# Attention layer: row maxima and output groups transposed by DMA in place of TensorE

## The chip, the cores and the metric

The kernel runs on one core of a Trainium2 chip. The core has TensorE (matrix products, into PSUM banks), VectorE, ScalarE and GpSimd, and the SyncE (SP) sequencer, which here only issues DMAs; ScalarE issues some too. The metric is the device time of one execution in microseconds (us). Each engine runs its own list of instructions in order; they are tied to each other by semaphores alone, all of them written by hand.

## The reference

```python
x  = L0_attn_x                                 # (2, 1024, 1024) f32
xn = layernorm(x)
q, k, v = xn @ wq, xn @ wk, xn @ wv            # 32 heads of 32
q, k = rotary(q), rotary(k)
scores = q k^T / sqrt(32), causal mask, softmax
attn = (softmax(scores) @ v) @ wo
ffn  = xn @ dequantize(W_q, scale, zero)^T     # 4-bit groups of 64
out  = x + attn + ffn
```

All products are made in f16 with both operands split into a high and a low part, so that a product is three matmuls.

## The kernel before, in words

There are three stages. The first normalises x, transposes it into `xnT_h` and `xnT_l`, and makes v of batch 0. The second (functions `qk_*`) has 32 steps, called n there too: TensorE makes a product of 512 tokens for q or k (48 matmuls, L1081 to L1083), VectorE multiplies by the tables (`rotate`, L957 to L960), GpSimd adds (L888, L889), ScalarE and VectorE split the result (L920, L937), and ScalarE issues its stores to DRAM (`chunk_out`, L757). In between VectorE unpacks the 4-bit weights in four blocks (`unpack`, L969 to L983, at n = 2, 5, 8, 11; each block two halves of four operations on 128x1024) and splits weights in 16 jobs (L1012). In the last steps score segments of the first two pairs are made already.

The third stage is the attention loop (`attn_*`): 64 iterations, one for each pair of batch and head. In iteration n TensorE makes, in nine units u = 0 to 8 (`unit`, L1431), the transposed scores of pair n; the plain score segments (L706) of pair n+2, twelve of them, from which VectorE takes the row maxima (`seg_max`, L723 and L726); the product with v of pair n-1 (`pv`, L1459 and L1460); and one piece of a projection (`piece`, L223 to L225). The segments use three banks: segment cnt waits until maximum cnt-3 has been taken. ScalarE takes exponentials of each unit into `p32` (L1286) and rounds them to f16, `p_h` (L1293); VectorE rounds the last 1152 columns (`high`, L1355, a CAST); GpSimd makes the residue `p_l` in six operations per pair (`low`, L1212), the last two of which wait for L1355. `p32` is single, so the exponentials of pair n+1 wait for the residues of pair n.

The row maxima: VectorE reduces them to `row_max` (L731) at the end of iteration n-2 for pair n. In the next iteration TensorE transposes them after unit 2 (`transpose_max`, L713), ScalarE writes the high part from PSUM (`copy_rows`, L745), VectorE the low part (`rows_low`, L737), and SP copies both into two rows of `q_st` (`max_rows`, L1096), so that the matmul subtracts the maximum. Unit 0 of the next iteration waits for these two DMAs.

The output groups: every four pairs fill a group of 128 columns, normalised in `o32`. At n%4 = 2 ScalarE writes `o_h` (L1258), at n%4 = 3 GpSimd writes `o_l` (L1228). TensorE transposes `o_h` at n%4 = 3 and `o_l` at n%4 = 0, each in eight blocks (`transpose_group`, L1468), and ScalarE copies each result out of the bank (`group_out`, L1270). Groups 0 to 9 go through `oT_s` to DRAM (`o_scr`), as the place of their transposes in `xnT` is still in use, and are loaded back (`load_oT`) at n = 39 to 42 (one DMA of 1 MB each) and at n = 48, 49 (512 KB each); groups 10 to 15 go straight into `xnT`. Piece 48, at n = 46, is the first that reads them.

SP's order in an iteration n is: load q and k of pair n+3 (four DMAs, `load_qk`), v of pair n+2, an addend, at some n a part of a weight slot or `load_oT`, then `max_rows` of pair n+1, the store of a piece, and the store of a group. Between the stages lies the hand-over: the last steps of `qk_*`, with the row maxima of pairs 0 and 1, the first exponentials (with a table load on ScalarE, L1286) and the first loads of SP's loop.

## Time and profile before

| | |
|---|---|
| median of 3 runs | 1330.09 us (1328.39 to 1330.99) |
| profiled execution, its own time | 1328.53 us |
| its span | 1326.7 us |
| mean granted clock of TensorE | 0.997 |
| TensorE busy | 1278.7 us (96%) |
| weight loads of TensorE | 706.7 us (53%) |
| VectorE busy | 997.7 us (75%) |
| ScalarE busy | 782.9 us (59%) |
| GpSimd busy | 800.4 us (60%) |
| chain that ended last | TensorE 62%, VectorE 19%, ScalarE 8%, issue 5% |

The profile is of one execution; times in its rows are microseconds from the span's start unless marked ns. Busy time of TensorE is modelled from pipelined matmuls, so the distance from one start to the next tells what a matmul costs: 0.22 us for 512 columns, though its row says 0.38. The attention loop begins at 485.9 us (its first unit) and its last unit is at 1247.4 us.

### The profile page before, as it was taken

The page shows a single profiled execution, that of the slowest core. Times are in us where ns is not written, and L with a number is a line of the kernel's source. Part 1 is how long each engine was busy: PE and PEld are TensorE (multiplying, and loading weights), DVE is VectorE, ACT ScalarE, POOL GpSimd, SP SyncE. Part 2 cuts the span into 40 slices and gives each one's busy share as a digit, 9 for nine tenths or more (in the row PEclk, how much of TensorE's full clock was granted, in tenths as well). Part 3 has the DMA queues.
Part 4 walks back from the last instruction along what each step waited for, and adds up shares of the span by engine and source line. Part 5 has one row for each costly group of instructions (what it writes and reads, how often), then busy time and mean ns, then how long its engine had stood idle before and what let it go on. Part 6 is the DMA issues. An engine that isn't in the chain of part 4 may idle for free.

```text
span 1326.7 us, 29140 instructions
## 1 busy us (share of the span) xinstructions
PE 1278.7 (96%) x10944; PEld 706.7 (53%) x10944; DVE 997.7 (75%) x2270; ACT 782.9 (59%) x1327; POOL 800.4 (60%) x552
## 2 busy tenths in 40 slices
PE   3999999999998999999999999999999999999998
PEld 1454444444443445666666666666666666666543
DVE  7897488875565777888888888888888888888221
ACT  4646111112222147888888888888888888887600
POOL 0000124223333228898999899899899999989700
PEclk9999999999999999999999999999999999999999
DMA  7555956524555446567744333343463352331141
GB/s 291 207 173 124 241 172 208 174 79 148 193 158 168 134 106 76 74 95 117 105 138 129 101 102 97 121 143 98 138 207 91 120 167 91 97 90 54 63 147 54
DMA packets 149130, 175.44 MB, mean 132 GB/s; under 512 B 46080, under 2 KB 103424, under 8 KB 148992
## 3 DMA queue, kind: packets, MB, share of 16 engines
q1 hardware_dynamic: 132128, 157.33, 43.2%
q10 hardware_dynamic: 16864, 16.26, 3.8%
q8 instruction: 88, 1.44, 0.5%
q14 instruction: 50, 0.41, 0.1%
HBM read 113.38 MB, written 59.90 MB: 131 GB/s over the span
## 4 chain that ended last, share of the span: by engine, by line
PE 62%; DVE 19%; ACT 8%; issue 5%; ACTq 3%; DMA 1%; SPq 1%; POOL 0%; POOLq 0%; DVEq 0%
PE bank L223 8%; PE bank L224 8%; PE bank L225 8%; PE bank L1431 8%; PE bank L706 7%; PE bank L1459 5%; PE bank L1460 5%; PE bank L1081 4%; PE bank L1082 4%; PE bank L1083 4%; DVE arena L937 3%; ACTq L757 3%; DVE arena L726 2%; ACT arena L1286 2%; DVE arena L1355 1%
## 5 line engine op out<-in xcount | busy, mean ns | idle before, releaser
L1212 POOL TENSOR_TENSOR arena<-arena 128x768 f16<-128x768 f32 x384 | 621.5, 1648 | 83.8 <-DVE arena L1355 72.9
L1286 ACT ACTIVATE arena<-bank 128x512 f32<-128x512 f32 x448 | 263.3, 588 | 78.9 <-PE bank L1431 78.5
L723 DVE CUSTOM_DVE_ANT_0 bank<-bank,arena 128x128 f32<-128x128 f32 (+3 forms) x512 | 242.8, 500 | 85.6 <-PE bank L706 85.4
L1293 ACT ACTIVATE arena<-arena 128x768 f16<-128x768 f32 (+1 forms) x320 | 248.4, 776 | 6.1
L223 PE MATMUL bank<-wslot,xnT_h 128*128 128x512 f16 x640 | 243.0, 380 | 2.1 <-ACT xnT_l L1270 1.2
L225 PE MATMUL bank<-wslot,xnT_l 128*128 128x512 f16 x640 | 242.0, 378 | 0.0
L224 PE MATMUL bank<-wslot,xnT_h 128*128 128x512 f16 x640 | 241.8, 378 | 0.0
L1431 PE MATMUL bank<-arena 98*128 98x128 f16 (+3 forms) x1152 | 221.3, 273 | 5.7 <-DMA arena<-arena 3.4
L706 PE MATMUL bank<-arena 96*128 96x512 f16 (+3 forms) x768 | 220.8, 327 | 1.5 <-DVE arena L726 0.3
L888 POOL TENSOR_TENSOR arena<-arena 128x512 f32<-128x512 f32 x32 | 52.4, 1637 | 248.3 <-DVE arena L960 248.2
L1081 PE MATMUL bank<-xnT_h,arena 128*128 128x512 f16 x512 | 194.8, 380 | 6.1 <-DVE arena L1058 3.7
L1082 PE MATMUL bank<-xnT_l,arena 128*128 128x512 f16 x512 | 194.8, 380 | 0.0
L1083 PE MATMUL bank<-xnT_h,arena 128*128 128x512 f16 x512 | 194.6, 380 | 0.0
L726 DVE TENSOR_REDUCE arena<-bank 128x1 f32<-128x512 f32 x256 | 169.6, 682 | 26.1 <-PE bank L706 26.1
L1459 PEld LDWEIGHTS bank<-arena 128*128 128x128 f16 x2304 | 160.4, 96 | 30.3
L1460 PE MATMUL bank<-arena 128*128 128x65 f16 x2304 | 176.2, 192 | 0.0
L1459 PE MATMUL bank<-arena 128*128 128x65 f16 x2304 | 175.8, 194 | 0.0
L1460 PEld LDWEIGHTS bank<-arena 128*128 128x128 f16 x2304 | 151.5, 98 | 30.2
L1431 PEld LDWEIGHTS bank<-arena 98*128 98x128 f16 x1152 | 90.9, 97 | 71.4 <-ACT arena L1286 21.4
L920 ACT ACTIVATE arena<-arena 128x512 f16<-128x512 f32 x64 | 36.9, 619 | 118.7 <-issue 72.9
L1286 ACT ACTIVATE arena<-arena 128x512 f32<-128x512 f32 x128 | 79.6, 622 | 41.7 <-DVE arena L1348 41.7
L225 PEld LDWEIGHTS bank<-wslot,xnT_l 128*128 128x128 f16 x640 | 61.5, 96 | 77.0 <-issue 0.3
(114 smaller groups left out, 1711.0 us busy)
## 6 DMA issues: line engine op xcount, KB each, us to landing
arena<-v_scr SPq DMA_DIRECT2D x64, 130.0 KB, 2.6
arena<-in_L_attn_x SPq DMA_DIRECT2D x16, 512.0 KB, 8.0
q_scr<-arena ACTq DMA_DIRECT2D x64, 128.0 KB
w_scr<-arena SPq DMA_DIRECT2D x32, 256.0 KB, 2.2
arena<-q_scr SPq DMA_DIRECT2D x64, 128.0 KB, 2.5
arena<-k_scr SPq DMA_DIRECT2D x64, 128.0 KB, 2.5
wslot<-w_scr SPq DMA_DIRECT2D x16, 512.0 KB, 4.3
arena<-in_L_attn_x SPq DMA_DIRECT2D x32, 256.0 KB, 3.2
```

The source lines that it names most:

```text
L223: pe.matmul(acc[:], xnT_h[:, c, at], w_h, start=(c == 0), stop=False)
L224: pe.matmul(acc[:], xnT_h[:, c, at], w_l, start=False, stop=False)
L225: ins = pe.matmul(acc[:], xnT_l[:, c, at], w_h, start=False, stop=(c == IC - 1))
L706: pe.matmul(segment_bank(cnt)[:, 0:w], q_st[0:KR, k, t * P:(t + 1) * P], k_st[0:KR, k, k0:k0 + w], start=True, stop=True).then_inc(s_a, 1)
L1081: pe.matmul(acc[:], qk_wh[:, w, c, ab], hi, start=(c == 0), stop=False)
L1082: pe.matmul(acc[:], qk_wh[:, w, c, ab], lo, start=False, stop=False)
L1212: nc.gpsimd.tensor_tensor(p_l[:, n % 2, cs], p32[:, cs], p_h[:, n % 2, cs], ALU.subtract).then_inc(s_lop, 1)
L1286: act.activation(p32[:, 512 * u:512 * u + 512], src, ACT.Exp, scale=scale).then_inc(s_exp, 1)
L1293: act.activation(p_h[:, n % 2, at:end], p32[:, at:end], ACT.Copy).then_inc(s_hi, 1)
L1431: ins = pe.matmul(acc[:, col:col + tiles * P], k_st[0:KR + 2, k, kt * P:(kt + 1) * P], q_st[0:KR + 2, k, t * P:(t + tiles) * P], start=Tru ...
L1459: pe.matmul(acc, p_h[:, n % 2, at:at + P], v, start=(kt == 0), stop=False)
L1460: ins = pe.matmul(acc, p_l[:, n % 2, at:at + P], v, start=False, stop=(kt == t))
```

## The change

- Row maxima: `row_max` is split into a high part (ScalarE, `rows_high`, at the head of an iteration) and a low part (VectorE, `rows_low`, after the first maximum and ahead of `high`, both operands in SBUF), side by side in `m_cols`. SP then transposes the 128x128 tile with one DMA (`turn_rows`, first in its iteration) into `m_rows`, and `max_rows` copies the rows from there. `transpose_max`, `ident32` and TensorE's waits for them are gone.
- Output groups 0 to 13 (`BY_PE = 14`) are moved by SP: groups 0 to 9 stored untransposed, one DMA for each half, and transposed when they are loaded back (one DMA for each group and half, four per iteration at n = 39 to 42, two at n = 48 and 49); groups 10 to 13 transposed from SBUF into `xnT` by one DMA for each half. Groups 14 and 15 stay as they were.
- `unpack` is done in halves: n = 2 and 3, 5 and 6, 8 and 9, 10 and 11.
- The stores of step n = 30 of `qk_*` are issued by SP, not ScalarE; an exponential of one element at n = 2 loads the table early.

```diff
-        UNPACK_AT = {2: 0, 5: 1, 8: 2, 11: 3}
+        UNPACK_AT = {2: (0, 0), 3: (0, 1), 5: (1, 0), 6: (1, 1), 8: (2, 0), 9: (2, 1), 10: (3, 0), 11: (3, 1)}
...
-        def transpose_max(pe, n):
-            wait(pe, s_mr, n + 1)
-            wait(pe, s_c[1], n - 2)
-            pe.transpose(turn[1][0:QT, 0:P], row_max, ident32).then_inc(s_mt, 1)
...
         def rows_low(dve, n):
             wait(dve, s_mth, n + 1)
-            nc.vector.scalar_tensor_tensor(mT_l[:, n % 2], turn[1][0:QT, 0:P], -MAX_SCALE, mT_h[:, n % 2],
+            nc.vector.scalar_tensor_tensor(m_cols[:, n % 2, QT:2 * QT], row_max, -MAX_SCALE, m_cols[:, n % 2, 0:QT],
                                            ALU.mult, ALU.subtract).then_inc(s_mtl, 1)
+        def rows_high(act, n):
+            wait(act, s_mr, n + 1)
+            wait(act, s_mt[n % 2], 16 * (n // 2))
+            act.activation(m_cols[:, n % 2, 0:QT], row_max, ACT.Copy, scale=-MAX_SCALE).then_inc(s_mth, 1)
...
+                if n == 2:
+                    act.activation(sd[:, 0, 0:1], ve[:, 0, 0:1], ACT.Exp)
...
-                if n < NGRP * CH - 1:
+                if n < NGRP * CH - 2:
...
-                if n == CONST_AT:
-                    nc.vector.tensor_copy(ident32, ident[:]).then_inc(s_i32, 1)
...
+            def turn_rows(n):
+                wait(sp, s_mth, n + 1)
+                wait(sp, s_mtl, n + 1)
+                if n >= 2:
+                    wait(sp, s_mrow[(n - 2) % 4], 32 * ((n - 2) // 4 + 1))
+                sp.dma_start_transpose(m_rows[:, n % 2, :].unsqueeze(1), m_cols[:, n % 2, :]).then_inc(s_mt[n % 2], 16)
+
             def max_rows(n):
+                wait(sp, s_mt[n % 2], 16 * (n // 2 + 1))
...
+            def load_oT(r, g):
+                c, t0 = g % 8, S * (g // 8)
+                sp.dma_start_transpose(xnT[r][:, c, t0:t0 + S].rearrange("p (t s) -> p t s", s=P),
+                                       o_scr[g, r]).then_inc(s_oTl[g // 8], 16)
+
+            def move_group(g, r):
+                src = (o_h, o_l)[r]
+                wait(sp, (s_oh, s_ol)[r], g + 1)
+                if g < 10:
+                    sp.dma_start(o_scr[g, r], src).then_inc(s_om[r], 16)
+                else:
+                    wait(sp, s_f, FIRST_O)
+                    sp.dma_start_transpose(xnT[r][:, g - 8, S:2 * S].rearrange("p (t s) -> p t s", s=P),
+                                           src).then_inc(s_om[r], 16)
...
             for n in range(PAIRS):
+                if n + 1 < PAIRS:
+                    turn_rows(n + 1)
                 if n + 3 < PAIRS:
                     load_qk(sp, n + 3)
...
                 if 39 <= n < 43:
                     wait(sp, s_f, 40)
-                    wait(sp, s_ow, 16 * 8)
-                    load_oT((n - 39) // 2, 4 * ((n - 39) % 2), 4, 0)
+                    for r in range(2):
+                        wait(sp, s_om[r], 16 * 8)
+                        for g in range(2 * (n - 39), 2 * (n - 39) + 2):
+                            load_oT(r, g)
...
                 maxima(0, 1)
+                if n + 1 < PAIRS:
+                    rows_low(dve, n + 1)
                 if n >= 1:
                     high(n - 1)
...
-                    if u == 2 and n + 1 < PAIRS:
-                        transpose_max(pe, n + 1)
```

## Rows read from the trace of the kernel before

**Rows 1.** A stretch: busy us of PE, PEld, DVE, ACT, POOL; clock, DMA share, GB/s.

```profile
929.10:976.60 47.50, 47.27 (x526) 29.01 (x524) 40.48 (x113) 39.44 (x73) 43.08 (x29) 1.00 0.47 146
```

**Rows 2.** Timeline of VectorE, lines 731 and 1355: start, us, engine, line, operation.

```profile
902.80 0.17 DVE L731 TENSOR_REDUCE arena<-arena 128x8 f32<-128x16 f32 x1
...
904.63 0.75 DVE L1355 CAST arena<-arena 128x1152 f16<-128x1152 f32 x1
...
916.87 1.60 DVE L1355 CAST arena<-arena 128x1152 f16<-128x1152 f32 x1
...
929.13 0.75 DVE L1355 CAST arena<-arena 128x1152 f16<-128x1152 f32 x1
...
952.09 0.75 DVE L1355 CAST arena<-arena 128x1152 f16<-128x1152 f32 x1
```

**Rows 3.** Timeline of TensorE, 906 to 932.

```profile
906.21 0.27 PE L713 MATMUL bank<-arena 128*8 128x128 f32 x1
...
906.32 0.61 PE L1468 MATMUL bank<-ident,arena 128*128 128x128 f16 x8
...
906.76 0.38 PE L1431 MATMUL bank<-arena 98*128 98x512 f16 x1
...
927.89 0.38 PE L1431 MATMUL bank<-arena 98*128 98x512 f16 x1
...
931.98 0.27 PE L706 MATMUL bank<-arena 96*128 96x256 f16 x1
```

**Rows 4.** Chain of waits, 905 to 925: start, us, what.

```profile
907.56 0.91 ACT arena L1270
...
916.97 1.08 DVE arena L1355
...
920.41 0.28 PE bank L706
```

**Rows 5.** Timeline of GpSimd, 905 to 918.

```profile
905.52 3.25 POOL L1212 TENSOR_TENSOR arena<-arena 128x768 f16<-128x768 f32 x2 [1.24 <-DVE arena L1355]
...
908.73 2.13 POOL L1228 TENSOR_TENSOR arena<-arena 128x1024 f16<-128x1024 f32 x1
...
911.39 6.47 POOL L1212 TENSOR_TENSOR arena<-arena 128x768 f16<-128x768 f32 x4
```

**Rows 6.** Timelines of VectorE and GpSimd in the second stage, 165 to 169.

```profile
165.29 2.35 DVE L937 TENSOR_TENSOR arena<-arena 128x512 f16<-128x512 f32 x2
...
165.45 1.65 POOL L888 TENSOR_TENSOR arena<-arena 128x512 f32<-128x512 f32 x1 [7.04 <-DVE arena L960]
...
167.06 1.71 POOL L889 TENSOR_TENSOR arena<-arena 128x512 f32<-128x512 f32 x1
```

**Rows 7.** Busy times in a stretch of iteration 39.

```profile
950.00:959.00 9.00, 8.85 (x94) 5.30 (x93) 8.22 (x23) 8.36 (x16) 7.76 (x7) 1.00 0.76 236
```

**Rows 8.** Timeline of SP's queue in one iteration.

```profile
926.29 0.51 SPq L766 DMA_DIRECT2D arena<-q_scr  x1
...
929.14 0.47 SPq L1109 DMA_DIRECT2D arena<-in_L_attn_x  x1
...
932.09 1.40 SPq L1096 DMA_DIRECT2D arena<-arena  x2
```

**Rows 9.** DMA issues: count, KB each, median us from issue to landing.

```profile
arena<-q_scr SPq DMA_DIRECT2D x64, 128.0 KB, 2.5
...
v_scr<-arena SPq DMA_DIRECT2D x16, 260.0 KB, 8.9
```

**Rows 10.** Timeline of TensorE in the second stage, at 248.

```profile
248.36 0.39 PE L1081 MATMUL bank<-xnT_h,arena 128*128 128x512 f16 x1 [2.08 <-DVE arena L960]
```

**Rows 11.** Waits of TensorE, 120 to 500: us in total, times, longest.

```profile
PE bank L1081 <- DVE arena L1058: 3.7, 1, 3.7
```

**Rows 12.** Chain of waits after that wait.

```profile
420.68 0.43 PE bank L1081
```

**Rows 13.** Chain of waits at the hand-over.

```profile
495.11 4.92 DMA arena<-arena
```

More of the change, by code:

```diff
@@ L65 @@
 AHEAD = 2
+BY_PE = 14
 def piece_at(p):
@@ L194, in build @@
         s_fe = sem("piece_evacuated")
+        s_om = [sem(f"o_{part}_moved") for part in ("high", "low")]
         s_oth = sem("oT_high_stored")
@@ L642, in build @@
         s_mr = sem("row_max_ready")
-        s_mt = sem("max_transposed")
-        s_mth = sem("max_rows_high_ready")
-        s_mtl = sem("max_rows_low_ready")
+        s_mt = [sem(f"max_transposed{k}") for k in range(2)]
+        s_mth = sem("max_high_ready")
+        s_mtl = sem("max_low_ready")
         s_b = sem("scoresT_unit_ready")
@@ L658, in build @@
         s_ot = sem("o_transposed")
-        s_ow = sem("oT_written")
         s_vh = sem("v_high_ready")
@@ L679, in turned_group @@
             return None
+        def turned_group(n):
+            moved = moved_group(n)
+            return moved if moved is not None and moved[0] >= BY_PE else None
         def last_bank(q):
@@ L1088, in qk_pe @@
                             segment(pe, cnt // NSEG, cnt % NSEG)
-                        if n == NGRP * CH - 2 and ab == 0 and c == 3:
-                            transpose_max(pe, 0)
         def attn_sync(sp):
+            def turn_rows(n):
[4 more added lines that the diff above has]
+                sp.dma_start_transpose(m_rows[:, n % 2, :].unsqueeze(1), m_cols[:, n % 2, :]).then_inc(s_mt[n % 2], 16)
             def max_rows(n):
-                for r, ready, src in ((0, s_mth, mT_h), (1, s_mtl, mT_l)):
-                    wait(sp, ready, n + 1)
+                wait(sp, s_mt[n % 2], 16 * (n // 2 + 1))
+                for r in range(2):
                     sp.dma_start(q_st[KR + r:KR + r + 1, n % 4, :].rearrange("a (t s) -> a t s", s=P),
-                                 src[:, n % 2, :]).then_inc(s_mrow[n % 4], 16)
+                                 m_rows[QT * r:QT * r + QT, n % 2, :]).then_inc(s_mrow[n % 4], 16)
             def load_addend(p):
@@ L1166, in attn_sync @@
                     wait(sp, s_f, 40)
-                    wait(sp, s_ow, 16 * 8)
-                    load_oT((n - 39) // 2, 4 * ((n - 39) % 2), 4, 0)
+                    for r in range(2):
+                        wait(sp, s_om[r], 16 * 8)
+                        for g in range(2 * (n - 39), 2 * (n - 39) + 2):
+                            load_oT(r, g)
                 if 48 <= n < 50:
                     wait(sp, s_f, 48)
-                    wait(sp, s_ow, 16 * 10)
-                    load_oT(n - 48, 0, 2, S)
+                    for r in range(2):
+                        wait(sp, s_om[r], 16 * 10)
+                        load_oT(r, n - 40)
                 if n + 1 < PAIRS:
@@ L1443, in pv @@
                     if n + 1 == PAIRS:
-                        wait(pe, s_otl, 15)
+                        wait(pe, s_otl, 15 - BY_PE)
                     elif turned_group(n + 1) is not None:
                         g, part = turned_group(n + 1)
-                        wait(pe, (s_oth, s_otl)[part], g + 1)
+                        wait(pe, (s_oth, s_otl)[part], g + 1 - BY_PE)
                 if t == 3:
```

123 lines of the change are left out of this document (51 added, 72 removed).

## The prediction

> **What bounds the kernel now.** I read the share table first (TensorE busy 96% of the span), then the granted clock (full in nearly every slice, so TensorE's time is its instructions and its stalls), then stretches of the attention loop, which is 64 iterations, one for each head of each batch. In the stretch of four iterations in [rows 1] TensorE has work for 47.27 of 47.50 us, VectorE 40.48, ScalarE 39.44, GpSimd 43.08. So TensorE ends last and GpSimd is second. The starts of the copy of line 1355, one per iteration [rows 2], give the iteration lengths: 12.24, 12.26 and, for the last two, 22.96, so 11.48 each; together 47.46 us. The two long ones (n%4 = 3 and 0) hold the transposes of a finished output group; TensorE has no gap in a short one. A long one is 0.77 us longer: 0.44 us are the eight transposes on TensorE (906.32 to 906.76 in [rows 3]), 0.33 us a stall. The chain of waits [rows 4] names the two stalls: in the first iteration the 1.0 us eviction of the group on ScalarE (L1270) makes the exponentials late; in the second it is the copy L1355 on VectorE, and through it the matmul of a score segment (L706 at 920.41).
>
> That second stall matters most here. The copy takes 0.75 us when alone but 1.60 us at 916.87 [rows 2]. GpSimd's four residue subtractions run from 911.39 to 917.86 [rows 5], and the copy ends 0.61 us after they do. From GpSimd's end to the released matmul it is 920.41 - 917.86 = 2.55 us: rest of the copy, a maximum, the sum of parts, another maximum. In an undisturbed iteration this matmul comes 931.98 - 927.89 = 4.09 us after the iteration's first one [rows 3], and the copy begins 1.24 us in (929.13 - 927.89). VectorE's path there is 1.24 + 0.14 (0.75 - 0.61) + 2.55 = 3.93 us, only 0.16 us shorter than TensorE's.
>
> The rule in the Trainium skill, "SBUF — State Buffer", two separate sides, is that VectorE and GpSimd share one port pair as an exclusive lock, also against a VectorE operation with two SBUF inputs. [Rows 2, 5] agree.
>
> **The change part by part.**
>
> (a) *Maxima turned by DMA.* TensorE loses one transpose per iteration, 0.11 us of its time (906.21 to 906.32, [rows 3]), so an iteration bound by it alone is 11.48 - 0.11 = 11.37. ScalarE and VectorE keep one small instruction each, earlier in the iteration. The one on VectorE now stands ahead of the copy: 0.17 us at most by a small one of its kind (L731 in [rows 2]); as neighbours overlap at their ends, I take 0.12. So the copy begins at 1.24 + 0.12 = 1.36, and TensorE is ready for the matmul at 4.09 - 0.11 = 3.98 against 1.36 + 0.14 + 2.55 = 4.05: the spare time is gone, and 0.07 us are lost. If GpSimd frees the copy x us into the iteration, the stall is x + 2.55 - 3.98 = x - 1.43.
>
> (b) *Groups 0 to 13 moved by DMA.* This takes 28 blocks of transposes (28 x 0.44 us) from TensorE and 28 evictions of 1.0 us from ScalarE; the cover lost is the time that the transposes gave VectorE. In four iterations GpSimd has from the copy's end to its own last subtraction 917.86 - 905.52 = 12.34 us with the group's residue (2.13 us) and 10.21 without it [rows 5]. It starts 0.89 us after the copy begins. In an 11.37 us iteration with the group it ends at 1.37 + 0.89 + 12.34 - 11.37 = 3.2 us into the next one; the boundary ahead of its last subtraction is at 1.6. Can the copy enter at such a boundary? In [rows 6] two back-to-back VectorE operations of two SBUF inputs end at 167.64 while GpSimd works from 165.45 to 167.10 and again from 167.06: the second went in at the boundary and took GpSimd almost nothing (1.71 against 1.65 us). I take that: the new small operation enters at 1.6, the copy at 1.73, stall 0.30. GpSimd then ends at about 3.57, and without a group at 3.57 + 10.21 - 11.67 = 2.1 in the following iteration, where the copy arrives too late for a boundary and waits until 2.2: stall 0.77. The other two lose 0.07 each. Four iterations: 4 x 11.37 + 0.30 + 0.77 + 0.14 = 46.69 us against 47.46. With 14 such rounds (n = 7 to 62) 10.8 us are gained. Bounds: 27.7 us without any stall (14 x 1.98), and 2 us lost if the copy has to wait for the last subtraction: then it starts 3.34 us in, the stall is 1.91, and four iterations are 47.6. The seven iterations before gain 7 x (0.11 - 0.07) = 0.3 (0.8 without the 0.07).
>
> (c) *Reading the groups back.* At n = 39 to 42 the DMA queue issues four transposing loads of 256 KB per iteration in place of one load of 1 MB, all ahead of the row maxima of the next pair, which TensorE needs at 11.37 us. In the kernel before, the loads of such an iteration (512 KB for the pair, 256 KB addend, 1 MB) are nearly all that moves in 9 us at a share of 0.76 [rows 7]; I count 8.5 us of data. Now the maxima's transpose (which waits for VectorE at 1.4 us) stands ahead of all of it. An issue takes 0.4 to 0.5 us, a batch of six 3.3 us, the two row copies 1.4 us [rows 8]; I take 0.6 us for a transposing issue. The batch is issued from 2.1 us, its data start 2.1 us later (taken from the 2.5 us of a 128 KB load in [rows 9]), and 8.5 us of data end at 12.7 to 12.9: 1.5 us late, four times, 6 us. This holds at the rate of plain loads; nothing in the trace shows a transposing DMA. Bounds: 0 (issues and data overlapping better than I add them) and 40 us (a third of the rate). At n = 48 and 49 there are two per iteration, done by about 10.7: free. Groups 10 to 13 are turned one half per iteration behind the maxima: free below 4 us each.
>
> By "DMA: Bandwidth & Descriptors" of the Trainium skill, Latency and other measured facts, a non-contiguous transpose ran at 261 GB/s; an estimate by that would be 4 us per megabyte, no slower than a plain load. No run so far shows it.
>
> (d) *The row transpose in a usual iteration.* Issued at about 1.4, landed by 4.5 if it takes a load's 2.5 us; SP is in its batch until 5.4 anyway, the row copies take 1.4 and land 2.3 later: 9.1 against 11.37. The cover is gone if a transpose needs over 6.2 us from issue to landing. Its cost is 0 there; the upper bound comes from the slowest small-piece DMA, 8.9 us [rows 9]: 2.7 us in each of 63 iterations.
>
> (e) *Unpacking in halves.* VectorE's block of eight steps makes TensorE wait 2.08 us once [rows 10]. Halved, it gains 2.2 with the neighbouring matmul's delay; but the fourth block's inputs are now loaded between n = 9 and n = 10, nine issues and a landing, which may hold VectorE about as long as its lead. Bounds: 2.8 gained, 2 lost.
>
> (f) *No identity in f32.* TensorE waits 3.7 us once for line 1058 [rows 11], and eight matmuls after it run at 0.43 us, which is 1.2 GHz, against 0.22 at 2.4 GHz [rows 12]: 3.8 + 8 x 0.21 = 5.5 us. VectorE itself comes only some 2 us earlier, since it works back to back there and the score segments, three banks ahead of it, tie TensorE to it. I take 2.0; bounds 0 and 5.5.
>
> (g) *The hand-over.* Before the second pair TensorE waits for a row DMA that takes from 495.11 to 500.03 to land [rows 13], behind the queue's other work. The early table load and the four stores taken from ScalarE save time ahead of this wait only, so it swallows them; the added transpose (0.6) stands in the same queue, and its own wait is covered by the loads. I take 0; bounds 3 gained, 4 lost.
>
> Sum: 10.8 + 0.3 + 2.2 + 2.0 + 0 - 6 = 9.3 us. The profiled execution took 1328.53 us (span 1326.7), so 1319.2; that execution lies 1.56 below the median of the runs (1330.09), which gives 1321.
>
> **The rivals.**
> - *GpSimd doesn't hold the copy up* (it drifts out of its way, and the loads of (c) fit). For it: GpSimd has 4.4 us free in four iterations. Against it: the 1.60 us copy, every fourth iteration. Time: 27.7 + 0.8 + 4.2 = 32.7 gained, 1297 beside the median, 1303 with the 6 us of (c) still paid; I take 1301.
> - *The transposing loads take the place of the stalls* at n = 39 to 42: with t us of data for each of the four, the maxima come 1.5 + 4 x (t - 1.2) late. From t = 1.8 us all other gains (15.3) are used up; at half the plain rate, t = 2.4, it is 6.3 x 4 = 25 us, so 1340. For it: sixteen loads stand ahead of what TensorE waits for, and each must rearrange elements of two bytes. Against: at the plain rate it is 1.5 us.
> - *The copy misses the boundary* (it arrives 0.25 us ahead of it): 2 us lost in place of 10.8 gained, 1334.
> - *The row transpose isn't hidden*: at 7 us from issue to landing 0.8 x 63 = 50 us, so 1371; it decides from 6.2 us.
>
> **How the numbers follow.** Forecast 0.38 (1321, its own range 1314 to 1327), no hold-up 0.22, slow loads 0.20, missed boundary 0.13, late row transpose 0.07. The range reaches from 1301 to 1341: half of the first rival and most of the second are in it. Faster by over 0.2%, which is about what can be told from no change: the forecast, the first rival and the mild ends of the next two, 0.66; within it 0.07; slower 0.27.
>
> **What would show it.** Four iterations of 46.7 us by the starts of L1355's successor, with two copies in four longer than 0.75 us (three short: first rival; one over 2.2 us: missed boundary). Idle TensorE ahead of the scores of a pair, released by a DMA, at n = 40 to 43 and nowhere else in the loop: 1.5 us each if (c) is right, more if the loads are slow; in every iteration if (d) is wrong. No wait at line 1058's place. The hand-over's wait for the DMA still near 4 us. I am wrong if TensorE's iterations are all 11.4 us, or if DMA waits fill them.

## The result and the profile after

The changed kernel takes 1346.26 us (median of 4 runs, 1343.61 to 1347.39); the kernel before, run beside it, 1330.54 (4 runs, 1328.39 to 1332.21). The ratio is 1.0116, with an interval of 1.0098 to 1.0134: slower, by 15.5 us. The profiled execution took 1343.61 us, its span is 1341.5, 14.8 more than before.

The page of the kernel after, parts 1 and 5:

```profile
PE 1265.6 (94%) x10656; PEld 691.9 (52%) x10656; DVE 1000.6 (75%) x2269; ACT 757.2 (56%) x1300; POOL 801.6 (60%) x553
...
L1448 PE MATMUL bank<-arena 98*128 98x128 f16 (+3 forms) x1152 | 222.0, 274 | 24.2 <-DMA arena<-arena 24.0
...
L714 PE MATMUL bank<-arena 96*128 96x512 f16 (+3 forms) x768 | 222.9, 329 | 13.5 <-DVE arena L728 13.5
```

TensorE and ScalarE did lose their work (13 and 26 us of busy time), and TensorE nevertheless ends later: the first unit of a pair (L1448, formerly L1431) now waits 24.0 us for the DMAs of the row maxima, the score segments (L714, formerly L706) 13.5 us for a maximum on VectorE.

The starts of VectorE's copy (L1372, formerly L1355), one per iteration, split the 15.2 us by which the 64th of them is late:

| intervals that end with copy | before, us | after, us | difference |
|---|---|---|---|
| first (all that lies ahead of the loop) | 501.76 | 501.49 | -0.3 |
| 2 to 39 | 450.3 | 450.4 | +0.1 |
| 40 to 44 | 59.72 | 72.87 | +13.2 |
| 45 to 48 | 47.46 | 45.79 | -1.7 |
| 49 to 52 | 47.47 | 51.26 | +3.8 |
| 53 to 64 | 141.66 | 141.78 | +0.1 |

So the loss lies where the groups are read back (n = 39 to 42 and 48, 49), and the gain of the usual rounds is hardly there. The answer to [rows 1] (busy us of PE, PEld, DVE, ACT, POOL; clock, DMA share, GB/s), for a usual round of four iterations, an iteration without group work, and the four slow intervals of n = 39 to 42 (those that end with copies 40 to 43):

```profile
726.79:774.10 47.31, 45.93 (x505) 27.81 (x504) 40.57 (x113) 37.58 (x70) 43.04 (x31) 1.00 0.35 105
739.72:751.12 11.40, 11.40 (x128) 6.97 (x127) 9.72 (x31) 9.21 (x18) 10.24 (x7) 1.00 0.32 97
952.56:1012.25 59.69, 47.96 (x504) 28.79 (x503) 39.38 (x114) 37.81 (x70) 43.03 (x29) 0.96 0.69 153
```

The usual round is 47.31 us (before 47.46), with TensorE busy 45.93 of it. A plain iteration is TensorE from end to end, 11.40 of 11.40. In the slow stretch TensorE is idle for 11.7 us of 59.7 (four waits of 3.10, 3.36, 1.81 and 3.46 us for row DMAs), and its mean granted clock is 0.96: about a microsecond after the second and the fourth of these waits the distance between matmuls of 512 columns goes from 0.22 to 0.43 us, which is 1.2 GHz; after the first and the third it stays at 0.22.

VectorE at the place of the 1.60 us copy of [rows 2], and GpSimd beside it, as in [rows 5] (timelines: start, us, engine, line, operation, count, idle before it and what ended that):

```profile
726.54 0.32 DVE L739 SCALAR_TENSOR_TENSOR arena<-arena 128x8 f16<-128x8 f32 x1
726.79 2.27 DVE L1372 CAST arena<-arena 128x1152 f16<-128x1152 f32 x1
728.98 0.68 DVE L728 TENSOR_REDUCE arena<-bank 128x1 f32<-128x512 f32 x1
```

```profile
719.32 2.15 POOL L1249 TENSOR_TENSOR arena<-arena 128x1024 f16<-128x1024 f32 x1
721.41 0.62 POOL L1240 TENSOR_TENSOR arena<-arena 128x256 f32<-128x256 f32 x1
721.99 6.45 POOL L1231 TENSOR_TENSOR arena<-arena 128x768 f16<-128x768 f32 x4
729.20 3.25 POOL L1231 TENSOR_TENSOR arena<-arena 128x768 f16<-128x768 f32 x2 [0.76 <-DVE arena L1372]
```

The small operation L739 goes in at a boundary between two subtractions, the copy behind it does not: it lasts until 0.6 us after GpSimd's last subtraction (728.44). This is the picture of most rounds. In those where TensorE waits for row DMAs as well (the copies 8, 16 and 32) the copy takes 0.75 us and the interval that ends with it 13.2 to 13.3 us.

SP's queue at n = 39, the answer to [rows 8]:

```profile
952.04 1.15 SPq L1098 DMA_TRANSPOSE arena<-arena  x1
...
956.17 0.47 SPq L1116 DMA_DIRECT2D arena<-in_L_attn_x  x1
956.73 3.15 SPq L1140 DMA_TRANSPOSE xnT_h<-o_scr  x2
959.93 2.66 SPq L1140 DMA_TRANSPOSE xnT_l<-o_scr  x2
962.64 1.42 SPq L1103 DMA_DIRECT2D arena<-arena  x2
```

Four transposing loads hold SP for 5.8 us, 1.3 to 1.6 each, where most plain DMAs hold it for 0.4 to 0.57; the copies of the row maxima (L1103) are issued 10.6 us after the iteration's first DMA. The DMA list, as in [rows 9], shows that the data are not slow once issued (median us from issue to landing):

```profile
arena<-arena SPq DMA_TRANSPOSE x64, 2.3
...
xnT_h<-o_scr SPq DMA_TRANSPOSE x10, 4.4
```

Ahead of the loop there are two readings. The chain of waits at the fourth block of the unpacking, near the place of [rows 10]:

```profile
256.64 6.35 DMA arena<-in_L_ffn_scale
263.02 0.70 DVE arena L980
263.74 1.24 DVE arena L983
...
269.40 0.61 DVE arena L965
270.06 0.39 PE bank L1082
```

and TensorE at the hand-over, where [rows 13] stood:

```profile
499.73 0.61 PE L1448 MATMUL bank<-arena 98*128 98x512 f16 x1 [5.80 <-DMA arena<-arena]
```

### The profile page after: what moved, and what is told of

It is laid out like the page before. It is cut to its first block, busy times and chain, and to the rows that moved or that the text cites. A ratio compares the mean times of both kernels' runs of the same rounds, so it can differ in the third digit from the quotient of the medians.

```text
span 1341.5 us, 28477 instructions
## 1 busy us (share of the span) xinstructions
PE 1265.6 (94%) x10656; PEld 691.9 (52%) x10656; DVE 1000.6 (75%) x2269; ACT 757.2 (56%) x1300; POOL 801.6 (60%) x553
## 4 chain that ended last, share of the span: by engine, by line
PE 64%; DVE 16%; SPq 6%; DMA 5%; ACT 4%; issue 3%; ACTq 1%; POOL 1%; POOLq 0%; DVEq 0%
PE bank L229 8%; PE bank L230 8%; PE bank L231 8%; PE bank L1448 8%; PE bank L714 8%; PE bank L1082 5%; PE bank L1083 5%; PE bank L1084 5%; PE bank L1475 4%; PE bank L1476 4%; DMA arena<-arena 3%; SPq L1140 2%; DVE arena L942 2%; DVE arena L728 2%; DVE arena L1372 2%
## 5 line engine op out<-in xcount | busy, mean ns | idle before, releaser
L1231 POOL TENSOR_TENSOR arena<-arena 128x768 f16<-128x768 f32 x384 | 621.2, 1648 | 100.3 <-DVE arena L1372 90.5
L1448 PE MATMUL bank<-arena 98*128 98x128 f16 (+3 forms) x1152 | 222.0, 274 | 24.2 <-DMA arena<-arena 24.0
L714 PE MATMUL bank<-arena 96*128 96x512 f16 (+3 forms) x768 | 222.9, 329 | 13.5 <-DVE arena L728 13.5
L1448 PEld LDWEIGHTS bank<-arena 98*128 98x128 f16 x1152 | 93.2, 97 | 88.9 <-DMA arena<-arena 25.6
L714 PEld LDWEIGHTS bank<-arena 96*128 96x128 f16 x768 | 72.5, 98 | 57.6 <-DVE arena L728 21.2
```

Source lines behind the costliest of these rows:

```text
L714: pe.matmul(segment_bank(cnt)[:, 0:w], q_st[0:KR, k, t * P:(t + 1) * P], k_st[0:KR, k, k0:k0 + w], start=True, stop=True).then_inc(s_a, 1)
L1231: nc.gpsimd.tensor_tensor(p_l[:, n % 2, cs], p32[:, cs], p_h[:, n % 2, cs], ALU.subtract).then_inc(s_lop, 1)
L1448: ins = pe.matmul(acc[:, col:col + tiles * P], k_st[0:KR + 2, k, kt * P:(kt + 1) * P], q_st[0:KR + 2, k, t * P:(t + tiles) * P], start=Tru ...
```

## The experiments

All ratios are against the kernel before, run beside each kernel on the same chip. Runs whose names begin with the same letter were made together, on one chip. The kernel before had medians from 1325.8 to 1330.5 us beside the different groups of runs, so a difference of medians across groups, also to the changed kernel, is uncertain by as much; for such pairs the starts of the last (64th) copy in the two profiles are given too. "Round" is four iterations by the starts of VectorE's copy around 730 us; the interval k is the one that ends with copy k.

### Where the loads stand, and how many

**x2_loads_behind**: the `load_oT` blocks at n = 39 to 42 and 48, 49 are moved behind `max_rows` and `move_group` on SP's queue.

```diff
-                if 39 <= n < 43: ... load_oT(r, g)      # ahead of max_rows(n + 1)
                 if n + 1 < PAIRS:
                     max_rows(n + 1)
...
                     move_group(*moved_group(n))
+                if 39 <= n < 43: ... load_oT(r, g)
```

> The transposing loads of n = 39 to 42 and 48, 49 are issued behind the row copies, not ahead of them. Theory A (issue time): each such DMA holds SP's sequencer 1.3 us, and what TensorE waits for stands behind four of them; with them behind, no wait of TensorE for a row DMA at n = 40 to 43 (under 1 us in all), time down by 13 to 16 us, to about 1331. Rival B (data): the loads fill the DMA queues, so the row transposes and loads of the next iteration are late in its place; at least half of the 16 us stays, time over 1338.

1332.40 us (1330.09 to 1334.3, 10 runs), ratio 1.0021 (1.001 to 1.0032): 13.9 us less than the changed kernel; the 64th copy comes 12.5 us earlier. Most of the loss hangs on the order of one queue. Not all of it: the intervals 42 to 45 are still 12.30, 11.93, 13.89 and 13.06 us.

**y3_plain_loads**: the same loads in their old place, but plain (the transposition is left out).

```diff
-                sp.dma_start_transpose(xnT[r][:, c, t0:t0 + S].rearrange("p (t s) -> p t s", s=P),
-                                       o_scr[g, r]).then_inc(s_oTl[g // 8], 16)
+                sp.dma_start(xnT[r][:, c, t0:t0 + S], o_scr[g, r]).then_inc(s_oTl[g // 8], 16)
```

> The changed kernel, but the 20 loads of the attention output at n = 39 to 42 and 48, 49 are plain DMAs of the same 256 KB each, in the same place on SyncE's queue; the transposition is left out. Theory A (the issue of a transposing DMA holds SyncE for 1.3 us, where a plain one takes 0.4 to 0.5): four issues take 2 instead of 5.2 us, iterations 39 to 42 fall from 14.9 to 11.5 to 12.3 us and the time by 10 to 14 us, to 1331 to 1335. Rival (what counts is their number and place ahead of the row maxima's DMAs, or the time until the data are there): iterations 39 to 42 stay above 14 us, 1342 to 1347.

1336.71 us (4 runs), ratio 1.007 (1.0045 to 1.0095): 9.5 less than the changed kernel by the medians, 6.1 by the ratios. SP's queue at n = 39:

```profile
957.50 0.86 SPq L1140 DMA_DIRECT2D xnT_h<-o_scr  x2
958.40 0.91 SPq L1140 DMA_DIRECT2D xnT_l<-o_scr  x2
959.35 1.91 SPq L1103 DMA_DIRECT2D arena<-arena  x2
```

The same bytes are issued in 1.8 instead of 5.8 us. The intervals 40 to 43 are 13.64, 13.05, 12.80 and 13.15 us instead of 14.68 to 15.04, not the 11.5 to 12.3 expected. From copy 39 to copy 52 the changed kernel takes 169.92 us, this one 162.11, x2_loads_behind 157.63. So the issue time is the larger part, 7.8 us; another 4.5 are the place of the plain loads ahead of the rows, 3.0 of them in the intervals 49 to 52. Neither expectation holds as a whole, and the time lies between them. At n = 48 and 49 hardly anything is gained: the intervals 49 to 52 take 50.57 us, against 51.26 in the changed kernel and 47.3 in an undisturbed round. There SP also issues, ahead of the rows, a 512 KB part of a weight slot; no run separates its share.

### The unpacking, and the order at the port

**x3_unpack_whole** (`UNPACK_AT = {2: 0, 5: 1, 8: 2, 11: 3}` again) and **x1_copy_first** (`high(n - 1)` ahead of `rows_low(dve, n + 1)`).

> The four blocks of unpacking are whole again at n = 2, 5, 8, 11, all else as after. Theory A: halving them cost, as the fourth block's inputs come late: TensorE waits 2.2 us once at step 11 and not 5.4 us at steps 12 and 13, so step 14 begins 2.7 us earlier, and the attention loop begins earlier by what the hand-over leaves of it; time down by 2 to 3 us, 1343.5. Rival B: the hand-over's DMA wait swallows it all: the first copy of the loop begins at 501.5 as after, time 1346.

1344.33 us (4 runs), ratio 1.0104 (1.0079 to 1.0129), 1.9 less than the changed kernel, which is within the scatter of either kernel's runs. In the profile the 3.5 us wait for L965 is gone and the two waits of the kernel before (2.5 us together) are back. But step 14 begins only 0.3 us earlier (281.83 against 282.12), not 2.7: the whole stage began 0.8 us later in this profile, and a step of TensorE ran for a while at 1.2 GHz, after a wait of 2.09 us that in the kernel before (2.08 us) was followed by full clock. The step in the kernel before, then in this run, then the step behind the 3.5 us wait of the changed kernel:

```profile
248.36:258.73 10.37, 10.37 (x49) 4.71 (x49) 7.34 (x8) 1.15 (x2) 6.28 (x4) 1.00 0.84 219
```

```profile
249.05:261.11 12.06, 12.06 (x48) 5.15 (x49) 7.34 (x8) 2.30 (x4) 6.25 (x4) 0.86 0.81 216
```

```profile
270.06:282.12 12.06, 12.06 (x49) 5.12 (x50) 11.92 (x12) 1.15 (x2) 5.12 (x4) 0.86 0.26 88
```

The first copy of the loop comes at 501.24, 0.25 us earlier than in the changed kernel: rival B of the expectation, the hand-over, is what the profile bears out.

> VectorE's copy for the pair before stands ahead of the small low-part operation again. Theory A: the small operation takes the opening between two of GpSimd's subtractions, GpSimd takes the port pair behind it, and the copy waits for one whole subtraction (2.27 us in place of 0.75); with the copy first it goes in at the opening itself, its longest row is under 1.1 us in iterations n%4 = 0, four iterations fall from 47.3 to about 46.3 us, and the time falls by about 14 us to 1332. Rival B: no VectorE operation of the copy's length gets in between two back-to-back subtractions: the copy still takes 2.2 us or more, four iterations stay at 47.3, time 1346 within 2.

1352.61 us (1352.25 to 1353.06), ratio 1.0173 (1.0156 to 1.019): 6 us more (the 64th copy 7.4 us later). VectorE in the fourth iteration:

```profile
726.32 0.83 DVE L1372 CAST arena<-arena 128x1152 f16<-128x1152 f32 x1
727.07 1.60 DVE L739 SCALAR_TENSOR_TENSOR arena<-arena 128x8 f16<-128x8 f32 x1
```

Now the copy goes in (0.83 us) and the 128x8 operation behind it, 0.16 us alone, waits for a whole subtraction. The round is 47.16 against 47.32, and the iterations with loads get longer (the intervals 40 and 41 are 16.0 and 16.4 us); SP's row transpose, which waits for that operation, would explain it. That GpSimd and VectorE exclude each other for the length of an instruction is what "SBUF — State Buffer", two separate sides, of the Trainium skill states; the trace agrees, down to an operation of eight columns. Neither expectation was right as a whole: the copy got its opening, and the round hardly gained.

**x4_all_three** puts these three edits together.

> All three edits at once: copy first, transposing loads behind the row copies, unpacking whole. If the three costs are separate they add: 14 + 15 + 2.5 us off 1346 is 1315, faster than the kernel before (1330). If the copy can't get in (rival B of the first) it is 1328; if the loads' data are the cost it is about 1325.

1331.30 us (1330.66 to 1332.27, 10 runs), ratio 1.0022 (1.0011 to 1.0034): above all three values expected (1315, 1328, 1325), and no better than the move of the loads alone (1332.40, same chip). With the loads behind the rows the copy's place costs nothing more, and the unpacking gains nothing that shows.

### What the fourth iteration loses

**y2_no_group_low**: the changed kernel with GpSimd's group residue cut to 8 columns.

```diff
-                nc.gpsimd.tensor_tensor(o_l, o32[:, g % 2].rearrange("p t h d -> p (t h d)"), o_h,
-                                        ALU.subtract).then_inc(s_ol, 1)
+                nc.gpsimd.tensor_tensor(o_l[:, 0:8], o32[:, g % 2].rearrange("p t h d -> p (t h d)")[:, 0:8],
+                                        o_h[:, 0:8], ALU.subtract).then_inc(s_ol, 1)
```

> The changed kernel, but GpSimd's subtraction for the low half of a group's output (128x1024, 2.15 us, once in four heads) is cut to 8 columns; the high half is moved and transposed in its place, so the number of DMAs is the same and the low part of the attention output is left out. If the 1.3 to 1.5 us that the fourth iteration takes more than the others come from GpSimd (its subtractions pushed back by 2.15 us, so that the copy misses its opening), the round falls from 47.3 to 45.6 to 45.8 us: 20 to 25 us less, 1320 to 1326 us. If they come from ScalarE's conversion of the group or from the group's DMAs, which are all still there, the round stays within 0.3 us of 47.3 and the time at 1341 to 1347.

1328.54 us (10 runs), ratio 0.9995 (0.9978 to 1.0013): 17.7 less than the changed kernel by the medians, 13.9 by the 64th copy. The round is 45.64 us, four times 11.41, and the copy takes 0.75 us in each. That is the size expected for the round; the total is above the 1320 to 1326 expected, as the loads still cost (the intervals 40 to 43 are 14.9 to 15.7 us). With GpSimd out of the way the intervals 8, 16 and 32 are still 13.31, 13.08 and 12.04 us: TensorE waits for row DMAs there, 3.7 us in all, and in these iterations a part of a weight slot stands ahead of them on SP's queue. GpSimd:

```profile
717.93 0.20 POOL L1249 TENSOR_TENSOR arena<-arena 128x8 f16<-128x8 f32 x1
...
737.55 3.24 POOL L1231 TENSOR_TENSOR arena<-arena 128x768 f16<-128x768 f32 x2 [1.17 <-DVE arena L1373]
```

**w3_no_row_port** takes away the other suspect: x1_copy_first, with the low half of the row maxima left out and a reduction of one SBUF input in its place.

> As the run with the copy first, but the low half of the row maxima is left out from the second head on (a 128x8 reduction of one SBUF input stands in its place, a form that never waited in the trace), so that the copy is VectorE's only operation per iteration that needs the port. Theory A (the second port operation's wait of 1.3 us is what the second iteration of a group loses): the round falls from 47.16 to 45.7 to 46.0, 17 to 20 us less than that run, 1332 to 1336 us. Theory B (GpSimd's 2.15 us push its own subtractions back, and ScalarE and TensorE wait for these): the round stays at 47.0 to 47.2, 1350 to 1353 us.

1346.30 us (4 runs), ratio 1.0163 (1.0147 to 1.018): 6.3 us less than x1_copy_first by the medians and 6.6 by the 64th copy, though the ratios differ by 1.3 us only. The four intervals are 11.42, 11.50, 12.32 and 11.41: a round of 46.65, between the two forecasts for the round; the time is below the one and above the other. No operation waits behind the copy any more; the copy enters at a boundary in one iteration and comes too late for one in the next:

```profile
724.33 0.84 DVE L1376 CAST arena<-arena 128x1152 f16<-128x1152 f32 x1
...
735.83 1.67 DVE L1376 CAST arena<-arena 128x1152 f16<-128x1152 f32 x1
```

The second port operation is worth 0.5 us of a round, GpSimd's group residue 1.0 (with the copy alone at the port) to 1.7.

**y1_pool_rows** was to do the same without leaving anything out: the low half on GpSimd (with a scaled float copy by ScalarE for it), in x4_all_three.

```diff
+                if n + 1 < PAIRS:
+                    rows_low(pool, n + 1)       # behind low(n - 1, 2), which waits for VectorE's copy
```

> Loads behind the row DMAs, unpack whole, ScalarE's half of the copy order as in the run with all three, and the low half of the row maxima on GpSimd (a 128x8 subtraction at the head of its iteration, from a scaled float copy that ScalarE writes) instead of VectorE. VectorE then has one operation per iteration that shares its port with GpSimd, the copy L1372-L1375. Theory A (VectorE has two such operations, one goes in at a boundary between GpSimd's subtractions, the other waits for a whole subtraction of 1.6 us): the wait goes, a round of four heads falls from 47.2 to 46.0 to 46.3 us, over 14 rounds 12 to 17 us less than the run with all three: 1314 to 1320 us. Theory B (the group's own 2.15 us on GpSimd is what the fourth iteration loses, whatever stands at the port): the round stays at 47.0 to 47.2, 1330 to 1333 us.

1480.97 us (4 runs), ratio 1.1138 (1.1108 to 1.1167). The row of the waits of TensorE, 550 to 1265 (us in total, times, longest):

```profile
PE bank L1452 <- DMA arena<-arena: 117.5, 44, 7.4
```

This tells nothing about the port. The operation stood behind GpSimd's last two residues, several us into the iteration, and SP's first instruction, the row transpose, waits for it with the whole queue behind. It does measure what the head of that queue is worth. **y4_spread**, the same with the loads spread over n = 39 to 46 and 48 to 51, was expected at 1308 to 1328 us and took 1500.40 (4 runs, ratio 1.1288, 1.1257 to 1.1319), for the same reason.

**z1_thirds**: x2_loads_behind, with the group residue in three pieces in three iterations.

```diff
+                c0, c1 = (0, 1024) if third is None else ((0, 384), (384, 704), (704, 1024))[third]
...
+                    elif n >= 7 and n % 4 != 2:
+                        g = (n - 7) // 4
+                        group_low(g, n - 7 - 4 * g)
```

> The run with the loads behind the row DMAs, and GpSimd's low half of a group's output (128x1024, 2.15 us) in three pieces of 384, 320 and 320 columns, one in each of the three iterations from n%4 = 3 on; the low half is moved one iteration later. Theory (GpSimd has 0.9 to 1.2 us free in an iteration; 2.15 us in one pushes its subtractions past the opening that the copy takes, 0.7 to 0.9 us do not): the round falls from 47.3 to 45.6 to 45.8 us, the copy takes 0.75 us in every iteration, 22 to 25 us less than that run: 1308 to 1311 us. Rival (any work that GpSimd gets beside its subtractions costs its own length, now or later): the round stays at 47.0 or more, 1329 to 1334.

1327.98 us (1325.62 to 1330.41, 10 runs), ratio 1.0004 (0.9991 to 1.0016); the 64th copy comes 5.2 us earlier than in x2_loads_behind. The copy takes 0.75 us in every iteration up to the last two, as the theory said, yet the round is 47.01, as the rival said: 11.96, 11.83, 11.82 and 11.40. GpSimd:

```profile
718.08 0.91 POOL L1250 TENSOR_TENSOR arena<-arena 128x384 f16<-128x384 f32 x1
...
738.64 3.24 POOL L1231 TENSOR_TENSOR arena<-arena 128x768 f16<-128x768 f32 x2 [0.84 <-DVE arena L1378]
741.84 0.80 POOL L1250 TENSOR_TENSOR arena<-arena 128x320 f16<-128x320 f32 x1
...
750.46 3.25 POOL L1231 TENSOR_TENSOR arena<-arena 128x768 f16<-128x768 f32 x2 [0.84 <-DVE arena L1378]
753.66 0.62 POOL L1240 TENSOR_TENSOR arena<-arena 128x256 f32<-128x256 f32 x1
...
761.87 3.25 POOL L1231 TENSOR_TENSOR arena<-arena 128x768 f16<-128x768 f32 x2 [1.17 <-DVE arena L1378]
```

The bound that fits these times is this. Copy and subtractions form a loop: GpSimd's last two residues need the copy, and the copy (exclusive at the port) needs GpSimd to be done with its other four. GpSimd's idle time ahead of L1231 is 1.17 us where TensorE sets the pace and 0.84 where the loop does, so only 0.33 us per iteration are free. A piece of 0.80 us (0.76 from start to start) costs 0.76 - 0.33 = 0.43: 11.40 + 0.43 = 11.83, as measured; this one length fixes the 0.33. Two others test it: the first piece, of 384 columns (0.87 from start to start), should cost 0.54, and its interval is 11.96; the whole residue of 2.15 (2.09 from start to start) should cost 1.76, 13.17 in all, and the long interval of w4_rows_only, below, is 13.16. It holds where the copy waits for GpSimd's fourth subtraction; where the copy overtakes at a boundary, as in w3_no_row_port, the residue cost 1.0.

**z3_before_thirds** asks the same of the kernel before.

> The kernel before, with GpSimd's low half of the group's output in the same three pieces and the second turn of the group one iteration later; nothing else of the change. Theory: the kernel before loses 1.8 us of its round of 47.46 in the same way (its copy took 1.60 us or more at n%4 = 0), and gets it back without any of the change: round 45.6 to 45.9, 1304 to 1310 us. Rival (in the kernel before the round is held by TensorE's transposes and ScalarE's evacuations of the group, which are all still there): round 46.8 to 47.5, 1321 to 1330 us.

1401.29 us (4 runs), ratio 1.055 (1.0525 to 1.0574), which decides nothing about the theory: TensorE's transposes of the low half stood in the iteration of the third piece, ahead of it in time. Waits of TensorE, 550 to 1265:

```profile
PE bank L1475 <- POOL arena L1230: 43.6, 13, 3.4
```

**w4_rows_only** keeps the row maxima's part and undoes the groups' part (`BY_PE = 0`, with `oT_s`, `store_group` and the wide plain loads of before).

> The changed kernel with the output groups handled as in the kernel before (transposes on TensorE, evacuation by ScalarE into a store tile, four wide plain loads); the row maxima, the unpacking, the hand-over and ScalarE's table load stay as changed. If the groups' transposing loads are the whole loss of n = 39 to 50 (16 us), that goes and the rest stands: round 47.2 to 47.5, 1326 to 1331 us. If the row transposes' 1.1 us of SyncE per iteration cost something themselves, iterations 39 to 42 (with one wide load each) and 48, 49 are above 12.5 us: 1331 to 1336.

1338.22 us (1333.83 to 1346.33, 4 runs), ratio 1.0115 (1.008 to 1.0151): above both values expected, and by the ratio no better than the changed kernel. Its runs scatter, and the profiled one is the lowest, so the profile doesn't show all that its median lost. In its trace the round is 13.16 + 3 x 11.41 = 47.39 us, with all 28 transposes and evictions of the groups in it: taking them away is worth 0.07 us a round. The second expectation holds in part: the intervals 40 to 43 are 13.33, 14.63, 13.04 and 12.05, and TensorE waits 3.8 us for row DMAs there, where the kernel before, with the same wide loads, waited for none; the intervals 49 and 50 are 11.75 and 12.28, below the 12.5 expected.

### Spreading the loads

**z2_thirds_spread**: z1_thirds with the unpacking whole, two loads per iteration over n = 39 to 46, one over 48 to 51. **z4_handover**: that with the stores of the last but one step on ScalarE again.

> As the run in thirds, with the unpacking whole and the transposing loads two per iteration over n = 39 to 46 and one per iteration over n = 48 to 51. If the 1 to 2 us that n = 42 to 44 and 48 to 50 still lose behind the row DMAs are SyncE's issue time (four times 1.3 us are 5.2 us in one iteration), they go: 5 to 8 us less than the run in thirds, and 2 us more for the unpacking: 1299 to 1304 us. If they come from the landing of the transposed data or from how many DMAs there are, as many are there and only the 2 us of the unpacking show: 1306 to 1309.

> As the run in thirds with the loads spread, but the q and k chunks of the last but one step are stored from ScalarE's queue as in the kernel before. If SyncE's queue at the hand-over (eight stores and two row transposes) is what delays the first heads, the first copy of VectorE comes 1.5 to 2.7 us earlier and the time falls by as much. If it is ScalarE's queue or the transposes themselves, the first copy stays within 0.5 us and the time within 1 us of that run.

1338.19 us (4 runs, 1.0082, 1.006 to 1.0105) and 1337.39 (5 runs, 1.0078, 1.0054 to 1.0101). Both missed their expectations by far. The intervals 40 to 46 are as long as undisturbed ones, so the issue time is out of the way, but the interval 47 is 26.9 and 25.8 us: the first piece that reads the groups waits for the last loads. z4_handover's first copy comes 0.5 us later than z2's (500.11 against 499.58) and its second 1.1 us earlier, where the first was expected 1.5 to 2.7 us earlier; its median is within the scatter.

**w1_best** is z4_handover with the loads ended at n = 45, **w2_group_whole** is that with the group residue whole, **v1_loads_to_44** is w1_best with the loads ended at n = 44. The last one's loads, against those of z4_handover:

```diff
-                if 39 <= n < 47: ... load_oT(r, n - 39)
+                if 39 <= n < 45:
+                    wait(sp, s_f, 40)
+                    for r in range(2):
+                        wait(sp, s_om[r], 16 * 8)
+                    for i in ((0, 3), (3, 6), (6, 9), (9, 12), (12, 14), (14, 16))[n - 39:n - 38]:
+                        for j in range(*i):
+                            load_oT(j % 2, j // 2)
```

> As the run in thirds with the hand-over's stores on ScalarE, the 16 loads over n = 39 to 45 (three, three, then two per iteration) instead of n = 39 to 46. If the stall of 14 to 15 us at the 47th copy was the first piece of the output product waiting for the loads issued in n = 46, it goes: 1321 to 1325 us. If it was the number of loads in flight or their own slowness, 8 us or more of it stay: 1331 or more.

> As w1_best, but GpSimd's low half of a group's output whole again (2.15 us in one iteration). From the rounds in the traces (47.01 in thirds, 47.32 whole) 14 rounds give 4 to 5 us: 1325 to 1330 us. If the pieces are worth nothing, within 1 us of w1_best.

> As w1_best, but the 16 transposing loads go three per iteration over n = 39 to 42 and two over n = 43 and 44, behind the row DMAs. If the 47th copy's 15.50 us was the first piece of the output product waiting for the loads issued in n = 45, the interval falls to 11.4 and the time by 4 us against w1_best, ratio to the kernel before 0.996 to 0.997. Rival (three loads in an iteration hold SyncE for 4 us and make the next rows late): n = 41 to 43 grow by 1 us or more each and the time stays within 1.5 us of w1_best.

1325.45 us (10 runs, one of them 1457.54 us, which the ratio leaves out; 0.999, 0.9977 to 1.0002), 1329.38 (9 runs, 1.0031, 1.0019 to 1.0043) and 1321.70 (6 runs, 1318.38 to 1325.2, 0.9953, 0.9936 to 0.9969). The waits of TensorE near 1040 in z2_thirds_spread, then in w1_best, show what went in two steps:

```profile
PE bank L229 <- DMA xnT_l<-o_scr: 12.9, 1, 12.9
```

```profile
PE bank L229 <- DMA xnT_l<-o_scr: 2.7, 1, 2.7
```

In v1_loads_to_44 the row is gone, the interval 47 is 11.41 (w1_best 15.50), and three transposing loads per iteration behind the rows cost nothing (the intervals 40 to 43 are 47.01 together). The thirds are worth 3.9 us by w1_best and w2_group_whole, as the rounds said. This version (the changed kernel with the group residue in thirds, the unpacking whole, the hand-over's stores back on ScalarE, and the loads spread behind the rows) is faster than the kernel before by 0.3 to 0.6%.

## Why the prediction was wrong

Forecast 1321 us, measured 1346.26, outside the range; the sign was wrong. Two steps failed most: the stall taken for the round in (b), and the time of a transposing issue in (c). Step by step:

- *(a), the plain iteration*: 11.37 plus 0.07 forecast, 11.41 measured: right within 0.03 us.
- *(b), the round*: 46.69 forecast, 47.32 measured, 0.14 instead of 0.77 us gained in each. The failed step is "the new small operation enters at 1.6, the copy at 1.73, stall 0.30": both were taken to get in at one boundary. Measured, the small operation gets in and the copy, 0.25 us behind it, waits for a whole subtraction (2.27 us), so that two intervals take 11.58 and 12.93; turned round (x1_copy_first), the small operation waits 1.60 us and the round is 47.16. With the copy as the only such operation (w3_no_row_port) the pattern is the one that was forecast, one entry and one late copy, and the round 46.65; as the copy stands first there, its nearness to 46.69 is in part luck. The rival "misses the boundary" (47.6, one copy over 2.2 us) was right in form, though not for its reason, an arrival 0.25 us too early.
- *Why the first rival was wrong too*: its "4.4 us free in four iterations" was no spare time. In an iteration 0.84 of the 1.17 us that GpSimd idles is the copy's own turn at the port, by z1_thirds, and 2.15 us of group residue, which the change leaves where it was, cost 1.0 to 1.7 us a round though TensorE and ScalarE are relieved of the group (y2_no_group_low 45.64). With the group's transposes and evictions still in place the round is 47.39 (w4_rows_only): the gain of the change's second half was sought on engines that did not set the long iteration.
- *(c), the loads*: 6 us forecast, about 15 measured in the changed kernel (+13.2 and +3.8, less the 1.7 that the next round gave back). The mechanism and place were right (the rows' DMAs queued behind the loads, n = 40 to 43); the mis-sized term is the issue: 0.6 us assumed for a transposing DMA, 1.3 to 1.6 measured, so that the batch of four holds SP for 5.8 us instead of 2.4. The iterations were 3.3 to 3.6 us longer, not 1.5. With plain loads, issued at 0.4 us each, the intervals 40 to 43 lost 5.3 us (y3_plain_loads, 52.64 less 47.32), near the 6 forecast. And n = 48, 49, counted as free, cost 3.8, of which plain loads took away only 0.7; the 512 KB part of a weight slot that stands in the same queue at n = 47 to 50 was no term of the forecast. The rival of slow loads gave nearly the time (1340) for another reason: the rate of the data, which was not low. "Advanced Engine Details and Errata" of the Trainium skill, X-Bar Transpose, has a transposing DMA as fast as a regular one; for 256 KB from issue to landing the trace agrees (4.0 us median, the same as for the plain loads of y3_plain_loads), for SP's time it does not (1.3 against 0.38 to 0.43).
- *(d), the row transpose in a usual iteration*: hidden, as forecast, while nothing disturbs the queue. The issue takes 1.14 us, the landing 2.3. It is not free beside wide loads (w4_rows_only, 3.8 us), and between 505 and 950 us TensorE waited four times for row DMAs, 4.4 us in all, where the forecast had none.
- *(e), the unpacking in halves*: 2.2 us gained forecast, 2.7 lost. By the starts of TensorE's steps the change is 2.66 us early at n = 11 (245.70 against 248.36), 0.97 late at n = 13 and 2.67 late at n = 14 (282.12 against 279.45). The lower bound (2 lost) was the nearer value, and its reason was the right one: the chain shows VectorE's fourth block behind a load of 6.35 us. Of the 5.3 us between step 11 and step 14, 3.6 are the wait and 1.7 the slow clock behind it. That clock doesn't belong to this edit alone: x3_unpack_whole lost the same 1.7 us behind a shorter wait.
- *(f), no identity*: 2.0 us forecast, 5.6 measured (2.66 late at n = 26, 2.91 early at n = 31): the upper bound, wait and slow clock both. The argument that VectorE, in its work back to back there, would tie TensorE again failed.
- *(g), the hand-over*: 0 forecast, 2.6 lost, as 2.91 us early at n = 31 are 0.27 at the first copy. The prediction said here that this wait swallows what is saved ahead of it, and yet added the 4.2 us of (e) and (f) to the sum in full: TensorE's wait for the row DMA was 3.37 us in the kernel before, 5.80 in the changed one and 5.99 in x3_unpack_whole. SP's queue, with four more stores and a row transpose whose issue took 3.7 us, issued the copies of the second pair's rows at 497.24, before 494.36. By the second copy, z4_handover gives 1.1 us of it back.

(e), (f) and (g) together were forecast 4.2 us gained and gave 0.3. With 2 instead of 10.8 us from the rounds and 15 instead of 6 lost at the loads, that is 21.7 of the 25 us between forecast and result; the rest isn't assigned, but for the waits named under (d). What stays open: why two operations can't enter at one boundary (the trace shows only that they don't), and how much of its round the kernel before would gain by the thirds alone (z3_before_thirds didn't show it), and so how much of v1_loads_to_44's 0.5% belongs to the change; without the thirds, by w2_group_whole less the 4 to 5 us of its last stall, some 1325 us would be left, an estimate from those two runs, beside 1325.78 for the kernel before on that chip. So the change alone, with its loads and its hand-over mended, would be about as fast as the kernel before.

## What to carry to other kernels

Before work is taken off an engine, find the loop that sets the long iteration: if two engines exclude each other at a port and each waits for the other's result, their idle time beside the other's operation is not spare, and only the difference between idle in a short and in a long iteration is (here 1.17 less 0.84 us). Before a second operation is put at such a port, even one of eight columns, count a whole operation of the other engine for it. Don't count a gain that lies ahead of a wait which swallows it. When DMAs are moved to one queue, add up the time that each issue holds the sequencer and put the bulk loads behind what the next iteration waits for, few per iteration and finished ahead of their reader (here two iterations; one iteration less cost 4 us).

## What the hardware showed that was not expected

- A transposing DMA holds SP for 1.14 us (128x128, SBUF to SBUF) or 1.3 us (128x1024, DRAM to SBUF), two to three times a plain one's 0.4 to 0.57, while the 256 KB loads land as fast.
- At a boundary between GpSimd's back-to-back subtractions one waiting VectorE operation gets in, and one right behind it waits for the next 1.6 us, also when it is 128x8 (1.60 instead of 0.16 us).
- A wait of TensorE may be followed by matmuls at 1.2 GHz or not: of four waits at n = 39 to 42, those of 3.36 and 3.46 us were, those of 3.10 and 1.81 us were not; a wait of 2.09 us was in x3_unpack_whole, one of 2.08 us at the same place was not in the kernel before. Where it was, one step of 10.36 us took 12.06.
